# Two-operand tensor operations in place of scalar forms on DVE, in the final stretch of a two-layer graph network kernel

## The diff under test

In the unrolled pairs the comparison is a `tensor_tensor` whose second input is the target column broadcast. `den` and `nm` are each two `tensor_tensor` operations with a semaphore wait between them, with constants from a new tile `tiny`, set once. The main loops keep their forms.

```diff
+            tiny = room(2 * STEP)[0].rearrange("p (k q) -> p k q", k=2)
...
-                        act.wait_ge(s_nm, s + 1)
+                        act.wait_ge(s_nm, 2 * s + 2)
...
+                        if isinstance(g, int) and g >= DONE:
+                            nc.vector.tensor_tensor(oh[:, u % BUF, :], iota_row[:, :],
+                                                    dloc[:, t % 2, col:col + 1].broadcast_to([P, P]), ALU.is_equal
+                                                    ).then_inc(s_oh1, 1)
+                            return
...
+                            nc.vector.memset(tiny[:, 0, :], 1e-16)
+                            nc.vector.memset(tiny[:, 1, :], 0.0)
...
-                                nc.vector.scalar_tensor_tensor(out=den[:, at], in0=own[:, at], scalar=1e-16,
-                                                               in1=by_block[:, at, D], op0=ALU.add, op1=ALU.add
-                                                               ).then_inc(s_den, 1)
+                                nc.vector.tensor_tensor(den[:, at], own[:, at], tiny[:, 0, :], ALU.add).then_inc(s_den, 1)
+                                dve.wait_ge(s_den, 2 * s + 1)
+                                nc.vector.tensor_tensor(den[:, at], den[:, at], by_block[:, at, D], ALU.add).then_inc(s_den, 1)
                             else:
-                                dve.wait_ge(s_den, s + 1)
+                                dve.wait_ge(s_den, 2 * s + 2)
...
-                                nc.vector.scalar_tensor_tensor(out=nm[:, at], in0=mv[:, at, 0], scalar=-1.0, in1=ri[:, at],
-                                                               op0=ALU.mult, op1=ALU.mult).then_inc(s_nm, 1)
+                                nc.vector.tensor_tensor(nm[:, at], mv[:, at, 0], ri[:, at], ALU.mult).then_inc(s_nm, 1)
+                                dve.wait_ge(s_nm, 2 * s + 1)
+                                nc.vector.tensor_tensor(nm[:, at], tiny[:, 1, :], nm[:, at], ALU.subtract).then_inc(s_nm, 1)
```

## What the kernel has to compute

```python
def _L0_gnn_ref(x, edge_index, W, b):          # layer 0
    xl = x @ W + b
    msg = norm[:, None] * xl[col]
    out = jax.ops.segment_sum(msg, row, num_segments=N)

def _L1_gnn_ref(x, edge_index, ...):           # layer 1
    h = x @ W
    e = jax.nn.leaky_relu(a_s[src] + a_d[dst], NEG_SLOPE)     # self loops appended
    e = jnp.exp(e - seg_max[dst])
    denom = jax.ops.segment_sum(e, dst, num_segments=N)
    alpha = e / (denom[dst] + 1e-16)
    out = jax.ops.segment_sum(h[src] * alpha[:, None], dst, num_segments=N)
    return out + bias

x = _layernorm(x + _L0_gnn_ref(...), axis=-1)
x = _layernorm(x + _L1_gnn_ref(...), axis=-1)   # 12500 nodes x 128, 400000 edges sorted by dst
```

## The kernel as it stood

| what | value |
|---|---|
| median of 3 executions | 8661.24 us (8658.32 to 8664.22) |
| profiled execution, its own time | 8651.45 us |
| its span | 8649.7 us |
| TensorE granted clock, mean | 0.583 |
| busy: PE, DVE, ACT, POOL | 54%, 61%, 13%, 72% |
| first and last `own` (L1974) | 8499.6 and 8629.8 us |
| L1919, the comparisons, whole kernel | 996.9 us in 3222, mean 309 ns |

### Profiler output for the unedited kernel

One profiled execution on the slowest core, in us unless ns is written; L12 is line 12 of the kernel. 1 busy time (PEld: TensorE's weight loads), 2 busy tenths in 40 slices (PEclk: granted clock), 3 DMA queues, 4 the chain that ended last, 5 costly groups with the idle time before them and its releaser, 6 DMA issues. The chain is left out here.

```text
span 8649.7 us, 116258 instructions
## 1 busy us (share of the span) xinstructions
PE 4669.6 (54%) x15968; PEld 3511.5 (41%) x15969; DVE 5246.2 (61%) x18949; ACT 1116.1 (13%) x3716; POOL 6261.2 (72%) x6561
## 2 busy tenths in 40 slices
PE   2174565664655654676644465465464564564555
PEld 1053454443444343454422344344343453443444
DVE  4877668567568567664554465455464564564568
ACT  1000000000000000000011231221221321311314
POOL 4576777777777777777567777777777777777774
PEclk9566766566666566665555555555555555555555
DMA  3121222222222222222142222222222222222222
GB/s 116 46 56 43 53 55 52 53 55 52 52 55 52 53 53 52 53 53 53 38 103 56 55 55 56 55 55 56 55 55 56 55 55 56 55 55 56 55 68 71
DMA packets 329424, 491.75 MB, mean 57 GB/s; under 512 B 113469, under 2 KB 225422, under 8 KB 328826
## 3 DMA queue, kind: packets, MB, share of 16 engines
q0 software_dynamic: 206400, 419.72, 20.8%
q1 hardware_dynamic: 83368, 49.02, 2.1%
q10 hardware_dynamic: 39314, 19.61, 0.8%
HBM read 456.73 MB, written 31.19 MB: 56 GB/s over the span
## 5 line engine op out<-in xcount | busy, mean ns | idle before, releaser
L632 POOL DMA_INDIRECT ring<-yt,gidx x3125 | 2990.9, 957 | 1046.6 <-issue 432.4
L1482 POOL DMA_INDIRECT ring<-hx,gidx x3125 | 2956.8, 946 | 955.1 <-issue 735.6
L1000 PE MATMUL ps_m<-ring,oh 128*128 x7808 | 2191.2, 424 | 1373.8 <-DVE oh L892 912.7
L1000 PEld LDWEIGHTS ps_m<-ring,oh 128*128 128x128 f32 x7808 | 1662.0, 272 | 1907.9 <-issue 1842.1
L1666 PE MATMUL ps_a<-ring,oh 128*128 x6444 | 1985.7, 486 | 367.3 <-DVE oh L1919 204.4
L1666 PEld LDWEIGHTS ps_a<-ring,oh 128*128 128x128 f32 x6444 | 1581.4, 306 | 771.6 <-issue 595.2
L892 DVE TENSOR_SCALAR oh<-iota_row,dloc 128x128 f32<-128x128 f32 x3904 | 1170.8, 300 | 614.5 <-issue 548.1
L899 DVE TENSOR_TENSOR y<-y,ps_m 128x128 f32 x3904 | 1120.8, 287 | 613.6 <-PE ps_m L1000 516.6
L1926 DVE SCALAR_TENSOR_TENSOR acc<-acc,fade,ps_a 128x130 f32 x3152 | 1102.2, 350 | 150.1 <-PE ps_a L1666 20.4
L1919 DVE TENSOR_SCALAR oh<-iota_row,dloc 128x128 f32<-128x128 f32 x3222 | 996.9, 309 | 273.3 <-PE ps_a L1666 219.2
L1541 ACT ACTIVATE ring<-ring,wcol 128x129 f32<-128x129 f32 x3125 | 918.4, 390 | 0.8
(11 more groups left out here) (284 smaller groups left out, 2129.0 us busy)
## 6 DMA issues: line engine op xcount, KB each, us to landing
ring<-yt,gidx POOLq DMA_INDIRECT x3125
ring<-hx,gidx POOLq DMA_INDIRECT x3125
xs<-in_x SPq DMA_DIRECT2D x48, 256.0 KB
hx<-hxs ACTq DMA_DIRECT2D x25, 260.0 KB
ring<-hx SPq DMA_DIRECT2D x25, 260.0 KB, 3.3
yt<-y SPq DMA_DIRECT2D x25, 256.0 KB, 2.6
x_dram<-x ACTq DMA_DIRECT2D x25, 256.0 KB
ring<-x_dram SPq DMA_DIRECT2D x25, 256.0 KB, 5.7
```

The lines of the kernel that those rows point to most:

```text
L632: pool.indirect_dma_start(ring[:, c % RING0, :], None, yt, bass.IndirectOffsetOnAxis(gidx[:, k % 2, at:at + 1], 0)).then_inc(s_get[c % LAN ...
L1000: pe.matmul(ps_a[u % BUF0][:, :], oh[:, u % BUF0, :], ring[:, bass.ds(slot, 1), :].rearrange("p o f -> p (o f)"), start=True, stop=True).t ...
L1482: pool.indirect_dma_start(ring[:, (c + OFF) % RING, :], None, hx, bass.IndirectOffsetOnAxis(gidx[:, t % 2, r:r + 1], 0)).then_inc(s_gath[c ...
```

## Timing with the edit

Run time stayed within half a per cent, up by 0.2%.

The changed kernel takes 8679.62 us (median of 16 executions, 8673.73 to 8685.88) against 8662.53 us of the kernel before, timed beside it (8657.40 to 8668.36): 17.1 us slower, a ratio of 1.002 with a 95% interval of 1.0012 to 1.0027. The profiled execution took 8681.98 us, its span is 8680.2 us. (The `add` stands two pairs behind its comparison, `LAG` being 2, not three as written ahead of the prediction; nothing hangs on it.)

A forecast was written before the change was run, and what follows sets the result against it. DVE's order of work was taken to pace the final stretch. Comparisons (0.25 us) plus `den` and `nm` (0.35 to 0.6) gave 0.6 to 0.85 us in each of 23 steps, 14 to 20 us: 8677 us, range 8660 to 8691.

The forecast's parts named there:

- That nothing is won, since tensor_tensor is held too: Final stretch, DVE: the new forms also read two SBUF inputs, so wait for GpSimd as before; no gain.
- The strongest way to the other side: Plain tensor_tensor escapes GpSimd: 0.75 us for each of up to three holds vanishes, time near 8625 us; no separate chance given.
- That `den`'s second half takes over the hold that `nm` had: In a step, `den`'s first half ends with L1507, its second meets L1497 and is held; both `nm` halves run free.
- That `den` and `nm` add 0.35 to 0.6 us in a step: On DVE's chain: two added small operations of some 0.18 us with waits between, 0.35 to 0.6 us a step.
- That the four comparisons add 0.25 us in a step: On DVE's chain: tensor_tensor 287 ns against 0.25 us, perhaps 0.06 us each, about 0.25 us for four a step.
- the tail behind the last `own`: After the final stretch, ScalarE's normalising sets the end; this tail was to hardly move.

## Review

### Why the prediction was right in its time, and which of its steps was not

The main cause: DVE sets the pace of the final stretch, and `den` and `nm`, split into two dependent operations each, put more work on its chain. With `den` alone split the stretch from first to last `own` grew from 130.1 to 140.7 us, with `nm` alone split to 137.2 us, with the comparisons alone changed to 130.3 us. One step of four blocks, there being 24 in the stretch, ordinarily took 5.82 us late in the kernel before and 6.38 us after. The whole change gave 145.7 us and 17.1 us in the time (8662.53 to 8679.62). The forecast was 8677 us, in a range of 8660 to 8691. The mechanism was the one forecast; that the time came so near its middle is partly luck, as two misses of opposite sign met in it.

**That nothing is won, since tensor_tensor is held too: right.** It was argued that `den` and `nm`, with two inputs in SBUF, wait for the end of a running GpSimd operation, and that their new forms would too. The new halves of `den` last 0.95 and 1.19 us for four columns and end with GpSimd's operations. With those operations cut to 128x4, `den` of the kernel before took 158 ns. This is what the Trainium skill says in "SBUF — State Buffer", section "Who interferes with whom": a DVE instruction with two SBUF inputs contends with a GpSimd instruction that reads SBUF. This case's traces agree, for both forms: 901 ns on average for `den` as scalar_tensor_tensor, 1066 ns for its second tensor_tensor, 0.12 to 0.17 us for either form of such a four-column operation where no long GpSimd operation ran beside it. Two SBUF tensors are not needed for a hold, though: the old comparison, which reads one tensor and a column as its scalar, took 0.99 us beside GpSimd's first operation and 0.25 us elsewhere. The strongest way to the other side, that plain tensor_tensor would run free and give some 8625 us, did not happen.

**That `den`'s second half takes over the hold that `nm` had: right, and seen in the traces.** `nm` went from 1.01 to 0.12 us in an ordinary step, and the number of holds in such a step stayed at three. The last step is the exception: before, only `nm` was held in it (1.05 us), afterwards both of its halves were, the second by GpSimd's next operation:

```profile
8656.41 0.86 DVE L2010 TENSOR_TENSOR ring<-ring 128x4 f32<-128x4 f32 x1
8657.22 1.26 POOL L1498 TENSOR_TENSOR ring<-ring 128x512 f32<-128x512 f32 x1
8657.31 1.18 DVE L2012 TENSOR_TENSOR ring<-ring 128x4 f32<-128x4 f32 x1
```

**That `den` and `nm` add 0.35 to 0.6 us in a step: right.** By the traces of the kernels with only one of them split it is 0.33 us for `den` (6.15 against 5.82 us) and 0.19 us for `nm` (6.01). With GpSimd's operations cut to four columns, and so without holds, the whole change costs 0.42 us in a step, some 0.2 us for each added operation. The rest of `den`'s price is order: statistics and aggregation, which had run in the shadow of GpSimd's third operation, now run behind it. With the first half of `den` moved one pair ahead, just before the first GpSimd operation, whose hold of the next comparison then ends where it ended before, a step of the changed kernel fell from 6.38 to 6.03 us, and the time from 17.1 to 8.8 us above the kernel before.

**That the four comparisons add 0.25 us in a step: wrong, and this is the step that failed.** The step took the difference of two durations, 0.25 us and 287 ns, for a cost. With the comparisons alone changed the kernel took 8651.36 us beside 8651.55 us, and an ordinary step 5.84 us against 5.82. The duration of a record is not what the engine needs before the next one: a free comparison was followed by its add 0.17 us after its start before (8601.82 to 8601.99), and 0.18 us in the new form (8614.20 to 8614.38). In the comparison that is held, the 0.07 us that it lasts longer (1.06 against 0.99 us) is taken up by `den` behind it, which then waits less (0.95 against 1.01 us). So nearly 6 of the 14 to 20 us forecast were not there: an ordinary step grew by 0.56 us where 0.6 to 0.85 us was forecast.

**What made up for it, by luck.** Three growths were not in the sum. The prediction counted the same cost for every step. In the changed kernel every fourth of the later steps took 6.7 to 7.1 us instead of 6.2 to 6.4, where the kernel before had 0.2 us more at most, except in one step of 6.40 us. The last step grew by 1.2 us, by the second hold shown above. And the tail behind the last `own`, said to hardly move, grew by 1.0 us. In such a fourth step one comparison is late:

```profile
8620.49 0.17 DVE L2001 BATCH_NORM_AGGREGATE ring<-ring 128x2 f32<-128x6 f32 x1
8621.13 0.29 DVE L1921 TENSOR_TENSOR oh<-iota_row,dloc 128x128 f32<-128x128 f32 x1 [0.47 <-PE ps_a L1667]
```

```profile
8525.91 0.12 DVE L2002 SCALAR_TENSOR_TENSOR ring<-ring 128x4 f32<-128x4 f32 x1
...
8527.10 0.28 DVE L1919 TENSOR_SCALAR oh<-iota_row,dloc 128x128 f32<-128x128 f32 x1 [0.27 <-issue]
```

By this reading a part of the change's cost is a shadow lost for the loads. What else lengthens these steps, and the tail, is open.

### What to carry to other kernels

Before replacing a form to escape a hold, look whether the new one still has two SBUF inputs: here it was held alike, and each operation that the new form added, with its wait, cost about 0.2 us where nothing hid it. Where holds are unavoidable, what matters is order. Look in the timeline for work that runs free beside the other engine, as the statistics and the aggregation did here (0.28 and 0.16 us beside GpSimd's third operation), and put it ahead of the operation that will be held. Moving one small operation to stand ahead of a hold took 0.35 us off a step. Price a short operation by start to start of neighbours in the timeline, not by the difference of durations.

### What the runs showed of the hardware beyond expectation

- Three short holds in a step, each of about 1 us, weighed more than forecast, which was a step of 4 us without them: with GpSimd's operations cut to four columns an ordinary step of the kernel before fell from 5.82 to 3.34 us, and the time by about 47 us (8653.74 to 8606.89).
- A held operation that was split in two was held twice (`den`: 0.95 and 1.19 us): GpSimd's next operation started at 8618.04 us, 0.1 us ahead of the second half, which waits for the first.
- A comparison that was started 0.2 us later into a running hold cost nothing: it ended with the hold (0.86 us instead of 1.06).
- The 128-column comparison costs DVE the same in both forms, 0.17 and 0.18 us from start to the next start, although their records last 0.25 and 0.26 us.
